# The attention product of a graph kernel as prefix and suffix sums over rows sorted by q

## The chip, the cores and the metric

One core of one Trainium2 chip runs the kernel. The metric is the device time of one execution in microseconds: three runs before the change took 1024.86, 1025.86 and 1026.49 us, median 1025.86.

## What is computed

For 32 graphs `x` of 256 channels by 512 nodes there are two layers. The change is in the first, a graph attention (cut to it):

```python
q = jnp.einsum('c,bcn->bn', wq, x)
k = jnp.einsum('c,bcn->bn', wk, x)
scores = q[:, None, :] + k[:, :, None]
scores = jnp.where(scores > 0, scores, NEG_SLOPE * scores)   # 0.01
att = jax.nn.softmax(scores, axis=-1)
agg = jnp.einsum('bcn,bmn->bcm', x, att)
out = relu(jnp.einsum('oc,bcm->bom', adj, agg) + bm[None, :, None])
x = layernorm(x + out)
```

A score depends on one q and one k alone, and the exponential of a score is the greater of two products, each of a factor of the node and a factor of the output row. The second layer (two similarity matrices over 256 channels, a masked sum, two products, a residual and a layer norm) is computed as before.

## The kernel before

The 32 graphs go through in 16 pairs, and `pipeline` runs a step for p = -2 to 15. In step p the second layer of pair p is computed, the attention of pair q = p + 1 and the first product of pair r = p + 2. Each engine has its program written out in a fixed order, with semaphores between engines; an instruction that waits holds up all that stands behind it on its engine. TensorE (PE) multiplies in f16 with high and low parts, three matmuls for one product (`product`, L290 to L297).

For pair r, `wx_matmuls` (L369) makes, for each of 8 tiles of 128 nodes, adj times x (256 columns), q and k; ACT (`xw_hi_tile`, L668) and DVE (`xw_lo_tile`, L1022) split it into parts. PE turns q and k; k goes out to DRAM as `k_line` (L841) and comes back over all partitions as `a_row` (L277). `t_rows` and `ab_rows` make of it the two factors of each output row, `uv_columns` those of each node. In step p, for pair q, ACT multiplies one factor (`vb_tile`, L628), DVE takes the greater product (`att_tile`, L1063) and ACT and POOL split the 128 x 512 tile (`att_hi_tile`, L636; L1474). PE then does `att_product` (L349): eight tiles, each four times three matmuls of 257 columns; column 257 is the denominator, whose inverse DVE takes (`den`, L1016) and ACT applies (`agg_tile`, L656). `turn_agg` (L359) transposes the result, ACT adds the bias and cuts at zero (`relu_tile`, L661), DVE and POOL add x (L1076, L1493), and a layer norm gives `h`, which is split (L764, L1457) and transposed by DMA (`turn_h`, L246).

PE's order in step p: eight `z` products of pair p (g = 0 to 7), `attention`, `turn_agg`, four `t_product`, three `wx_product` of pair r, `add_transposed` 0 and 1, `norm_rows`, the other `wx_product` with `add_transposed` 2 and 3 between, `v_product` 0, `k_rows`, `v_product` 1 and 2, `turn_k`, `v_product` 3, four `o_product`. POOL's order: eight low parts of attention, two `x_lo` of pair r, `o_power`, two adds of x, `y_rstd`, `r_l`, four low parts of h.

## Time and profile before

| | |
|---|---|
| the three runs, median | 1025.86 us |
| span of the profiled execution, first to last instruction | 1024.5 us |
| PE busy, granted clock | 1003.1 us (98%), 0.999 |
| DVE, ACT, POOL busy | 781.1, 662.1, 386.7 us |
| instructions | 19570 |

The profiled execution has no time of its own beside its span; the median is 1.4 us longer. Busy time of an engine is the sum of its instructions without overlap. PE is matrix multiplication, DVE VectorE, ACT ScalarE, POOL GpSimd, SP the queue for DMAs. The clock of PE is given as a share of 2.4 GHz.

### The profile page before, as it was taken

How to read it: one execution, taken by the hardware profiler on the slowest of the kernel's cores; microseconds unless marked ns; L12 is line 12 of the kernel's file. 1: busy time of each engine (PE TensorE's matmuls, PEld its weight loads, DVE VectorE, ACT ScalarE, POOL GpSimd, SP SyncE). 2: the span in 40 equal slices, each digit the busy share in tenths (PEclk: the TensorE clock that was granted, in tenths of full speed). 3: DMA queues.
4: the chain of work that ended last, by engine and by line, in shares of the span. 5: the costliest groups of instructions: out<-in, count | busy, mean ns of one | idle time of the engine just before them, and what ended most of it. 6: DMA issues, size and time to landing. Idle time of an engine off the chain costs nothing.

```text
span 1024.5 us, 19570 instructions
## 1 busy us (share of the span) xinstructions
PE 1003.1 (98%) x7091; PEld 683.8 (67%) x7091; DVE 781.1 (76%) x2322; ACT 662.1 (65%) x1288; POOL 386.7 (38%) x345
## 2 busy tenths in 40 slices
PE   8899999999999999999999999999999999999997
PEld 5567648576685857768485775848577584866663
DVE  5976877878787787878768787877868777786857
ACT  2767675766767566676766658576675867666524
POOL 0425334262533426253342625325162542514301
PEclk9999999999999999999999999999999999999999
DMA  7010222314031231402213130221413023131211
GB/s 267 1 42 1 42 63 63 83 42 104 12 73 62 61 86 42 104 2 74 71 48 99 42 96 9 65 81 43 104 42 83 23 63 83 42 63 43 42 42 42
DMA packets 85200, 62.66 MB, mean 61 GB/s; under 512 B 64256, under 2 KB 64880, under 8 KB 85104
## 3 DMA queue, kind: packets, MB, share of 16 engines
q1 hardware_dynamic: 84880, 61.35, 21.8%
q8 instruction: 56, 0.92, 0.4%
q14 instruction: 40, 0.33, 0.1%
q10 hardware_dynamic: 224, 0.06, 0.0%
HBM read 28.84 MB, written 16.83 MB: 45 GB/s over the span
## 4 chain that ended last, share of the span: by engine, by line
PE 89%; DVE 5%; ACT 2%; DMA 2%; POOL 1%; issue 1%; SPq 1%; DVEq 0%; ACTq 0%; POOLq 0%
PE bank L294 27%; PE bank L295 27%; PE bank L296 27%; PE bank L494 3%; PE bank L366 3%; PE bank L529 1%; PE bank L301 1%; DMA a_row<-k_line 1%; PE bank L318 1%; DVE y_stat L1084 1%; DMA knobs<-in_sigma 0%; DVE att L1068 0%; POOL att_lo L1457 0%; DMA k_line<-k_out 0%; DVE y L1076 0%
## 5 line engine op out<-in xcount | busy, mean ns | idle before, releaser
L1474 POOL TENSOR_TENSOR att_lo<-att,att_hi 128x512 f16<-128x512 f32 x128 | 149.3, 1167 | 321.8 <-ACT att_hi L639 321.7
L294 PE MATMUL bank<-xw_hi,att_hi 128*128 128x257 f16 x512 | 140.4, 274 | 2.3 <-DVE xw_lo L1026 1.4
L294 PE MATMUL bank<-ht_hi,z_hi 128*128 128x256 f16 x512 | 139.6, 273 | 0.0
L296 PE MATMUL bank<-ht_hi,z_lo 128*128 128x256 f16 x512 | 139.6, 273 | 0.0
L295 PE MATMUL bank<-ht_lo,z_hi 128*128 128x256 f16 x512 | 139.6, 273 | 0.0
L296 PE MATMUL bank<-xw_hi,att_lo 128*128 128x257 f16 x512 | 139.5, 272 | 0.0
L295 PE MATMUL bank<-xw_lo,att_hi 128*128 128x257 f16 x512 | 139.1, 272 | 0.0
L1183 DVE TENSOR_TENSOR z_lo<-bank,z_hi 128x512 f16<-128x512 f32 x128 | 88.2, 689 | 48.3 <-ACT z_hi L717 48.3
L658 ACT ACTIVATE agg_t<-bank,den_inv 128x256 f32<-128x256 f32 x128 | 58.2, 472 | 79.1 <-DVE den_inv L1019 78.6
L1457 POOL TENSOR_TENSOR att_lo<-h,att_hi 128x512 f16<-128x512 f32 x60 | 67.6, 1160 | 104.0 <-DVE t_lo L1209 95.4
L295 PE MATMUL bank<-wvo_lo,ht_hi 128*128 128x512 f16 x256 | 97.0, 379 | 0.0
L296 PE MATMUL bank<-wvo_hi,ht_lo 128*128 128x512 f16 x256 | 97.0, 379 | 0.0
L294 PE MATMUL bank<-wvo_hi,ht_hi 128*128 128x512 f16 x256 | 97.0, 379 | 0.0
L1068 DVE SCALAR_TENSOR_TENSOR att<-a_row,u_col,bank 128x512 f32<-128x512 f32 x120 | 88.7, 739 | 7.2 <-POOL att_lo L1474 7.2
L639 ACT ACTIVATE att_hi<-att 128x512 f16<-128x512 f32 x128 | 80.1, 626 | 21.2 <-DVE att L1068 20.8
L747 ACT ACTIVATE z_hi<-bank 128x512 f16<-128x512 f32 x64 | 37.9, 595 | 81.1 <-PE bank L296 81.1
L717 ACT ACTIVATE z_hi<-bank 128x512 f16<-128x512 f32 x128 | 75.0, 586 | 23.2 <-PE bank L296 23.1
L633 ACT ACTIVATE bank<-b_row,v_col 128x512 f32<-128x512 f32 x120 | 80.7, 680 | 1.1
L1493 POOL TENSOR_TENSOR y<-y,x_in 128x512 f32<-128x512 f32 x32 | 47.2, 1477 | 90.4 <-ACT y L665 90.4
L294 PE MATMUL bank<-wm_hi,x_hi 128*128 128x258 f16 x256 | 70.2, 274 | 2.9 <-DVE xw_lo L1026 1.7
L296 PE MATMUL bank<-wm_hi,x_lo 128*128 128x258 f16 x256 | 69.8, 273 | 0.0
L295 PE MATMUL bank<-wm_lo,x_hi 128*128 128x258 f16 x256 | 69.7, 272 | 0.0
(198 smaller groups left out, 2603.7 us busy)
## 6 DMA issues: line engine op xcount, KB each, us to landing
x_in<-in_x SPq DMA_DIRECT2D x16, 1024.0 KB, 7.2
out_y<-o SPq DMA_DIRECT2D x30, 512.0 KB, 2.9
a_row<-k_line SPq DMA_DIRECT2D x14, 512.0 KB, 4.3
agg_t<-in_wl SPq DMA_DIRECT2D x4, 256.0 KB, 3.8
y<-in_wg SPq DMA_DIRECT2D x1, 1024.0 KB, 9.5
o<-in_wv SPq DMA_DIRECT2D x1, 1024.0 KB, 11.7
h<-in_woT SPq DMA_DIRECT2D x1, 1024.0 KB, 13.7
out_y<-o SPq DMA_DIRECT2D x4, 256.0 KB, 2.0
```

Source lines behind the costliest of these rows:

```text
L294: pe.matmul(dst, ah, bh, start=(i == 0 and first), stop=False, skip_group_check=skip)
L295: pe.matmul(dst, ah, bl, start=False, stop=False, skip_group_check=skip)
L296: last = pe.matmul(dst, al, bh, start=False, stop=(i == n - 1), skip_group_check=skip)
L633: act.activation(vb_of(q, g), b_row[:, j, :], ACT.Copy, scale=v_col[:, j, n:n + 1])\
L639: act.activation(att_hi[:, g // NC, g % NC, :], att[:, g % 2, :], ACT.Copy)\
L658: act.activation(agg_t[:, k // NC, k % NC, :], att_bank(q, k)[:, 0:O], ACT.Copy, scale=den_inv[:, k:k + 1]).then_inc(s["agg_done"], 1)
L717: act.activation(z_hi[:, g, :], bank[g % 4][:], ACT.Copy).then_inc(s["z_hi_done"], 1)
L1068: dve.scalar_tensor_tensor(out=att[:, g % 2, :], in0=a_row[:, j, :], scalar=u_col[:, j, n:n + 1], in1=vb_of(q, g), op0=ALU.mult, op1=ALU.max)\
L1183: dve.tensor_tensor(z_lo[:, g, :], bank[g % 4][:], z_hi[:, g, :], ALU.subtract)\
L1457: pool.tensor_tensor(h_lo[:, k, :], h_of(q)[:, k, :], h_hi[:, k, :], ALU.subtract)\
L1474: pool.tensor_tensor(att_lo[:, n[0], n[1], :], att[:, g % 2, :], att_hi[:, n[0], n[1], :], ALU.subtract).then_inc(s["att_lo_done"], 1)
L1493: pool.tensor_tensor(y[:, k, :], y[:, k, :], x_of(q)[:, k // 2, k % 2, :], ALU.add)\
```

## The change

The attention product, its weights and their splitting are gone: `att_tile`, `att_hi_tile`, `vb_tile`, `att_product`, `den`, `k_rows`, `xw_hi_tile`, `xw_lo_tile`. In their place, for each pair r in step p:

- `wx_product` (now the first work of PE in a step) gives f32 rows `xs`: k, q, 256 columns and a one. PE turns q, and q goes to DRAM and back over all partitions (`q_line`, `q_row`).
- `rank_tile` on DVE counts for each node the nodes with a greater q, ties by index; `count_tile` on ACT counts for each output row the nodes whose sum with its k is positive, by the sum of signs.
- `scatter` on POOL writes the rows of `xs` to DRAM at their ranks (four indirect DMAs of 128 rows a graph), and `load_sorted` on SP reads them back, four neighbours to a partition.
- `first_terms` and `chain` add the weighted rows within a partition, down for one factor and up for the other; `base_sums` on PE (two f32 matmuls with triangles of ones) sums over partitions, and `base_tile` and POOL's `add_base` add that.
- `store_table` writes both sums to DRAM, 513 rows, and `pick` on POOL gathers one row for each output row (again four indirect DMAs a graph).
- In the next step `weights`, `agg_tile` and `combine` weigh and add the two halves and divide by the denominator, and `turn_agg` goes on as before.

`xs`, `q_row`, `sums`, `base` and `picked` exist once, for one pair. `o_norm` moves from DVE to ACT, and `x` is loaded and split a step earlier (`load_x(r + 1)`, `x_hi_tile(r + 1)`, `x_lo_tile(r + 1)`).

PE's order in a step becomes: eight `wx_product` of pair r, `z` 0 to 7 (with `turn_q` after g = 1), `turn_agg`, four `t_product`, `add_transposed` 0 and 1, `norm_rows`, `base_sums` of graph 0, `v_product` 0, `add_transposed` 2, `base_sums` of graph 1, `add_transposed` 3, `v_product` 1 and 2, and the rest as before. DVE's: `weights` and `combine` of graph 0, four `o_stat`, `o_mean`, `weights` and `combine` of graph 1, `z_lo` with ranks 0 to 3 among the last three, the adds and statistics of y with ranks 4 to 7, `sq`, `t_lo`, `neg_g`, two `h`, `t_lo(2)`, `columns_in` 0, `t_lo(3)`, `chain` 0, two `h`, `masked_rows`, `columns_in` 1, `chain` 1, and the rest as before. Steps -2 to 0 have orders of their own, in which pairs 0, 1 and 2 pass through the same stages.

```diff
+            def load_q_row(r):
+                sp.wait_ge(s["q_line_landed"], 16 * r + 16)
+                wait(sp, s["rank_done"], 8 * r)
+                wait(sp, s["count_done"], 8 * r)
+                sp.dma_start(q_row[:].rearrange("p j n -> p (j n)"),
+                             q_line.rearrange("n p -> (n p)").partition_broadcast(P)).then_inc(s["q_row_landed"], 16)
+            def load_sorted(r, j):
+                sp.wait_ge(s[f"scattered{j}"], 64 * r + 64)
+                sp.dma_start(xs[:, j, :, 1:1 + ROW], sorted_rows[j].rearrange("(p i) c -> p i c", i=NC))\
+                    .then_inc(s[f"sorted{j}"], 16)
+                sp.dma_start(q_max[:, j:j + 1], sorted_rows[j][0, 0:1].partition_broadcast(P))\
+                    .then_inc(s[f"sorted{j}"], 16)
+            def store_table(r, j):
+                sp.wait_ge(s["sums_done"], 2 * r + j + 1)
+                wait(sp, s[f"picked{j}"], 64 * r)
+                sp.dma_start(table[j][1:N + 1, 0:HALF].rearrange("(p i) c -> p i c", i=NC), sums[:, j, :, 0:HALF])\
+                    .then_inc(s[f"table_landed{j}"], 16)
+                sp.dma_start(table[j][0:N, HALF:2 * HALF].rearrange("(p i) c -> p i c", i=NC),
+                             sums[:, j, :, HALF:2 * HALF]).then_inc(s[f"table_landed{j}"], 16)
...
+            def step(p, l0, new):
+                if p < 0:
+                    return early(p)
+                q, r = p + 1, p + 2
+                if new:
+                    load_q_row(r)
+                    load_sorted(r, 0)
                 if p >= 1:
                     store(p - 1)
+                if new:
+                    load_sorted(r, 1)
+                if r + 1 in range(PAIRS):
+                    load_x(r + 1)
+                if new:
+                    store_table(r, 0)
+                if l0:
                     turn_h(q)
...
+            def base_sums(r, j):
+                pe.wait_ge(s["chain_step"], 6 * (2 * r + j + 1))
+                up, down = base_banks(r)
+                pe.matmul(up[:, 0:HALF], before[:], sums[:, j, NC - 1, 0:HALF], start=True, stop=True)
+                pe.matmul(down[:, 0:HALF], after[:], sums[:, j, 0, HALF:2 * HALF], start=True, stop=True)\
+                    .then_inc(s["base_mm"], 1)
+            def turn_agg(q):
+                for k in range(4):
+                    j, c = k // 2, slice((k % 2) * P, (k % 2 + 1) * P)
+                    if k % 2 == 0:
+                        pe.wait_ge(s["agg_done"], 8 * q + 4 * j + 4)
+                    for m in range(NC):
+                        last = pe.transpose(turn_bank(q, k)[:, m * P:(m + 1) * P], picked[:, j, m, c], ident[:])
+                    last.then_inc(s["to_mm"], 1)
...
+            def xs_tile(r, k):
+                act.wait_ge(s["wx_mm"], 8 * r + k + 1)
+                if k % NC == 0:
+                    wait(act, s["chain_step"], 6 * (2 * r - 1 + k // NC))
+                act.activation(xs[:, k // NC, k % NC, 0:OW], wx_bank(r, k)[:, 0:OW], ACT.Copy)\
+                    .then_inc(s["xs_done"], 1)
+            def q_line_out(r):
+                act.wait_ge(s["q_out_mm"], r + 1)
+                wait(act, s["q_line_landed"], 16 * r)
+                act.activation(q_out[0:2 * NC, :], q_bank(r)[0:2 * NC, 0:P], ACT.Copy).then_inc(s["q_out_done"], 1)
+                act.wait_ge(s["q_out_done"], r + 1)
+                wait(act, s["q_row_landed"], 16 * r)
+                act.dma_start(q_line, q_out[0:2 * NC, :]).then_inc(s["q_line_landed"], 16)
...
+            def count_tile(r, k):
+                j, n = k // NC, k % NC
+                if k == 0:
+                    act.wait_ge(s["q_row_landed"], 16 * r + 16)
+                if n == 0:
+                    wait(act, s["row_at_done"], 2 * r - 1 + j)
+                wait(act, s["count_done"], 8 * r + k - 1)
+                act.activation(act_junk[:, k % 2, :], q_row[:, j, :], ACT.Sign, bias=xs[:, j, n, 0:1],
+                               accum_out=count[:, k:k + 1]).then_inc(s["count_done"], 1)
...
+            def first_terms(r, j):
+                act.wait_ge(s["uv_done"], 2 * r + j + 1)
+                wait(act, s[f"table_landed{j}"], 32 * r)
+                act.activation(sums[:, j, 0, 0:HALF], xs[:, j, 0, 2:2 + HALF], ACT.Copy, scale=u_col[:, j, 0:1])
+                act.activation(sums[:, j, NC - 1, HALF:2 * HALF], xs[:, j, NC - 1, 2:2 + HALF], ACT.Copy,
+                               scale=v_col[:, j, NC - 1:NC]).then_inc(s["first_done"], 1)
...
+                act.wait_ge(s["weight_done"], 2 * q + j + 1)
+                act.activation(picked[:, j, n, 0:O], picked[:, j, n, 0:O], ACT.Copy,
+                               scale=weight[:, j, n, 0:1]).then_inc(s["agg_scaled"], 1)
...
+                elif new:
+                    for k in range(8):
+                        xs_tile(r, k)
+                        agg_tile(q, k)
+                    z_hi_tile(0)
+                    z_hi_tile(1)
+                    q_line_out(r)
+                    for g in range(2, 5):
+                        z_hi_tile(g)
+                    for k in range(3):
+                        z_hi_tile(5 + k)
+                        count_tile(r, k)
+                    count_tile(r, 3)
+                else:
+                    if l0:
+                        for k in range(8):
+                            agg_tile(q, k)
+                    for g in range(8):
+                        z_hi_tile(g)
+                if l0:
                     for k in range(4):
                         relu_tile(q, k)
                 if p > 0:
+                    for k in range(4):
+                        o_norm(p - 1, k)
+                t_hi_tile(0)
+                t_hi_tile(1)
+                if at(p, 0):
+                    q_line_out(r)
+                if new:
+                    for k in range(0 if at(p, 0) else 4, 8):
+                        count_tile(r, k)
+                t_hi_tile(2)
+                if new:
+                    uv_columns(r, 0)
+                    first_terms(r, 0)
+                t_hi_tile(3)
+                if l0:
                     h_hi_tile(0)
                     h_hi_tile(1)
+                if new:
+                    base_tile(r, 0)
+                v_hi_tile(0)
+                if new:
+                    uv_columns(r, 1)
+                    first_terms(r, 1)
+                    ab_columns(r)
+                if l0:
                     h_hi_tile(2)
                     h_hi_tile(3)
                 exp_tile(0)
                 if new:
+                    base_tile(r, 1)
                 exp_tile(1)
                 k_scale()
                 v_hi_tile(1)
                 v_hi_tile(2)
+                if r + 1 in range(PAIRS):
+                    x_hi_tile(r + 1, 0)
                 for j in range(2):
                     act.wait_ge(s["kt_mm"], 2 * p + j + 1)
                     act.activation(kt_hi[:, j], halves[4 + j], ACT.Copy).then_inc(s["kt_hi_done"], 1)
+                if r + 1 in range(PAIRS):
+                    x_hi_tile(r + 1, 1)
...
+            def rank_tile(r, k):
+                j, n = k // NC, k % NC
+                if k == 0:
+                    dve.wait_ge(s["q_row_landed"], 16 * r + 16)
+                if n == 0:
+                    wait(dve, s["rank_at_done"], 2 * r - 1 + j)
+                wait(dve, s["rank_done"], 8 * r + k - 1)
+                dve.scalar_tensor_tensor(out=junk[:, k % 2, :], in0=q_row[:, j, :], scalar=xs[:, j, n, 1:2],
+                                         in1=ties[:, (NC - 1 - n) * P:(2 * NC - 1 - n) * P],
+                                         op0=ALU.subtract, op1=ALU.is_gt,
+                                         accum_out=rank[:, k:k + 1]).then_inc(s["rank_done"], 1)
...
+            def chain(r, j):
+                done = 6 * (2 * r + j)
+                dve.wait_ge(s["first_done"], 2 * r + j + 1)
+                for n in range(3):
+                    up, down = n + 1, NC - 2 - n
+                    if n > 0:
+                        dve.wait_ge(s["chain_step"], done + 2 * n - 1)
+                    dve.scalar_tensor_tensor(out=sums[:, j, up, 0:HALF], in0=xs[:, j, up, 2:2 + HALF],
+                                             scalar=u_col[:, j, up:up + 1], in1=sums[:, j, up - 1, 0:HALF],
+                                             op0=ALU.mult, op1=ALU.add).then_inc(s["chain_step"], 1)
+                    if n > 0:
+                        dve.wait_ge(s["chain_step"], done + 2 * n)
+                    dve.scalar_tensor_tensor(out=sums[:, j, down, HALF:2 * HALF], in0=xs[:, j, down, 2:2 + HALF],
+                                             scalar=v_col[:, j, down:down + 1],
+                                             in1=sums[:, j, down + 1, HALF:2 * HALF],
+                                             op0=ALU.mult, op1=ALU.add).then_inc(s["chain_step"], 1)
...
+            def combine(q, k):
+                j, n = k // NC, k % NC
+                dve.wait_ge(s["agg_scaled"], 8 * q + k + 1)
+                if n == 0:
+                    dve.wait_ge(s["weight_done"], 2 * q + j + 1)
+                dve.scalar_tensor_tensor(out=picked[:, j, n, 0:O], in0=picked[:, j, n, HALF:HALF + O],
+                                         scalar=weight[:, j, n, 1:2], in1=picked[:, j, n, 0:O],
+                                         op0=ALU.mult, op1=ALU.add).then_inc(s["agg_done"], 1)
...
+            def scatter(r, j):
+                cols = slice(NC * j, NC * j + NC)
+                pool.wait_ge(s["rank_done"], 8 * r + 4 * j + 4)
+                wait(pool, s[f"scattered{j}"], 64 * r)
+                pool.tensor_copy(rank_at[:, cols], rank[:, cols]).then_inc(s["rank_at_done"], 1)
+                pool.wait_ge(s["rank_at_done"], 2 * r + j + 1)
+                wait(pool, s[f"sorted{j}"], 32 * r)
+                for n in range(NC):
+                    pool.indirect_dma_start(sorted_rows[j], bass.IndirectOffsetOnAxis(rank_at[:, NC * j + n:NC * j + n + 1], 0),
+                                            xs[:, j, n, 1:1 + ROW], None).then_inc(s[f"scattered{j}"], 16)
...
+            def add_base(r, j):
+                pool.wait_ge(s["base_done"], 2 * r + j + 1)
+                for n in range(NC):
+                    last = pool.tensor_tensor(sums[:, j, n, :], sums[:, j, n, :], base[:, j, :], ALU.add)
+                last.then_inc(s["sums_done"], 1)
+            def pick(r, j):
+                pool.wait_ge(s[f"table_landed{j}"], 32 * r + 32)
+                pool.wait_ge(s["row_at_done"], 2 * r + j + 1)
+                if r == 0:
+                    pool.wait_ge(s["table_edges"], 64)
+                else:
+                    pool.wait_ge(s["to_mm"], 4 * r - 2 + 2 * j)
+                for n in range(NC):
+                    pool.indirect_dma_start(picked[:, j, n, :], None, table[j],
+                                            bass.IndirectOffsetOnAxis(row_at[:, NC * j + n:NC * j + n + 1], 0))\
+                        .then_inc(s[f"picked{j}"], 16)
...
+                if new and p > 0:
+                    scatter(r, 0)
+                if l0:
+                    y_odd_adds(q)
+                    y_power(q)
+                if new and p > 0:
+                    scatter(r, 1)
+                r_power(p)
+                if new:
+                    if at(p, 0):
+                        scatter(r, 0)
+                        scatter(r, 1)
+                    rows(r, 0)
+                    rows(r, 1)
+                    add_base(r, 0)
+                if l0:
+                    h_lo_tile(q, 0)
+                    h_lo_tile(q, 1)
+                if new:
+                    pick(r, 0)
+                if l0:
+                    h_lo_tile(q, 2)
+                    h_lo_tile(q, 3)
+                if new:
+                    add_base(r, 1)
+                if r + 1 in range(PAIRS):
+                    x_lo_tile(r + 1, 0)
+                if new:
+                    pick(r, 1)
+                if r + 1 in range(PAIRS):
+                    x_lo_tile(r + 1, 1)
```

## Rows read from the trace of the kernel before

**Rows 1.** The page: busy us, share of the span and instructions of each engine.
```profile
PE 1003.1 (98%) x7091; PEld 683.8 (67%) x7091; DVE 781.1 (76%) x2322; ACT 662.1 (65%) x1288; POOL 386.7 (38%) x345
```
**Rows 2.** Stretches: us, busy (instructions) of PE, PEld, DVE, ACT, POOL, clock, DMA, GB/s.
```profile
161.29:221.44 60.15, 60.15 (x437) 41.49 (x436) 46.52 (x140) 40.76 (x79) 24.57 (x21) 1.00 0.23 62
...
402.52:462.68 60.16, 60.16 (x438) 41.46 (x436) 46.52 (x140) 40.76 (x79) 24.57 (x21) 1.00 0.22 63
```
**Rows 3.** PE in order of time, start and us: fusing, attention product, tail of a step.
```profile
29.36 3.60 PE L331 MATMUL bank<-h,o 128*128 128x512 f32 x8
...
512.06 0.27 PE L294 MATMUL bank<-xw_hi,att_hi 128*128 128x257 f16 x1
...
522.67 2.02 PE L366 MATMUL bank<-ident,agg_t 128*128 128x128 f32 x16
...
545.45 0.38 PE L294 MATMUL bank<-wvo_hi,ht_hi 128*128 128x512 f16 x1
...
559.27 0.38 PE L294 MATMUL bank<-ht_hi,ul_hi 128*128 128x512 f16 x1
```
**Rows 4.** DMA: pieces of the chain of waits, then issues with median us to landing.
```profile
365.19 4.04 DMA k_line<-k_out
...
369.25 4.26 DMA a_row<-k_line
...
out_y<-o SPq DMA_DIRECT2D x30, 512.0 KB, 2.9
a_row<-k_line SPq DMA_DIRECT2D x14, 512.0 KB, 4.3
...
out_y<-o SPq DMA_DIRECT2D x4, 256.0 KB, 2.0
```
**Rows 5.** Single lines, duration ns min/median/max: what issuing holds a queue.
```profile
L841 ACTq DMA_DIRECT2D k_line<-k_out x14: 269/270/535, 122.7 to 907.0; - x14
...
L250 SPq DMA_TRANSPOSE ht_hi<-att_hi x15: 1322/1323/2774, 121.2 to 957.1; - x15
...
L253 SPq DMA_TRANSPOSE ht_lo<-att_lo x15: 1912/1955/2906, 124.3 to 963.8; - x15
...
L1496 POOL TENSOR_TENSOR y_var<-y_mv,eps x16: 201/202/205, 65.8 to 950.5; 128x4 f32<-128x4 f32 x16
```
**Rows 6.** DVE in order of time; then lines of DVE and POOL.
```profile
529.23 0.26 DVE L1194 SCALAR_TENSOR_TENSOR vb<-bank,ident 128x128 f32<-128x128 f32 x1
...
536.24 0.35 DVE L1226 TENSOR_SCALAR neg_gs<-neg_g,c_grav 128x2 f32<-128x2 f32 x2
...
547.23 1.67 DVE L1278 SCALAR_TENSOR_TENSOR a_l<-a_g,s_g,a_l 128x256 f32<-128x256 f32 x4
...
560.14 0.74 DVE L1068 SCALAR_TENSOR_TENSOR att<-a_row,u_col,bank 128x512 f32<-128x512 f32 x1
560.79 0.68 DVE L1183 TENSOR_TENSOR z_lo<-bank,z_hi 128x512 f16<-128x512 f32 x1
...
L1068 DVE SCALAR_TENSOR_TENSOR att<-a_row,u_col,vb x8: 737/752/2208, 32.2 to 49.5; 128x512 f32<-128x512 f32 x8
...
L1076 DVE TENSOR_TENSOR y<-y,x_in x32: 691/941/1480, 60.8 to 946.8; 128x512 f32<-128x512 f32 x32
...
L1493 POOL TENSOR_TENSOR y<-y,x_in x32: 1269/1474/1718, 61.6 to 947.4; 128x512 f32<-128x512 f32 x32
...
L1485 POOL TENSOR_TENSOR x_lo<-x_in,x_hi x28: 2127/2132/2221, 94.6 to 877.3; 128x1024 f16<-128x1024 f32 x28
...
L1457 POOL TENSOR_TENSOR att_lo<-h,att_hi x60: 1152/1160/1166, 119.7 to 962.6; 128x512 f16<-128x512 f32 x60
```
**Rows 7.** PE in order of time: ends of the start's stages; last, the chain's piece.
```profile
21.14 0.27 PE L296 MATMUL bank<-wm_hi,x_lo 128*128 128x258 f16 x1
...
72.16 0.39 PE L294 MATMUL bank<-ht_hi,ul_hi 128*128 128x512 f16 x1 [0.74 <-DVE ht_lo L1171]
...
139.29 0.38 PE L296 MATMUL bank<-ht_hi,ul_lo 128*128 128x512 f16 x1
...
943.94 1.86 PE bank L366 x16
```
**Rows 8.** A wait in the start, and stretches with columns as in rows 2.
```profile
47.65 0.27 PE L294 MATMUL bank<-xw_hi,att_hi 128*128 128x257 f16 x1 [1.44 <-DVE xw_lo L1026]
...
44.00:48.00 4.00, 2.56 (x10) 1.01 (x9) 3.93 (x13) 2.94 (x6) 1.31 (x2) 1.00 0.00 0
...
1018.00:1020.00 2.00, 0.00 (x0) 0.00 (x0) 1.93 (x6) 0.81 (x1) 0.73 (x2) 1.00 0.35 131
1020.00:1024.50 4.50, 0.00 (x0) 0.00 (x0) 0.98 (x5) 0.81 (x1) 0.73 (x2) 0.70 0.47 175
```

More of the change, by code:

```diff
@@ L27 @@
 F16 = mybir.dt.float16
+U32 = mybir.dt.uint32
 ALU = mybir.AluOpType
@@ L76, in build @@
         exponent = sb("exponent", [4])
-        shift = sb("shift", [1])
+        before, after = sb("before", [P]), sb("after", [P])
+        ties = sb("ties", [7 * P])
         bias_m = sb("bias_m", [OC])
@@ L131, in build @@
         kt_hi, kt_lo = t_hi[:, 0:2], t_lo[:, 0:2]
-        h_hi, h_lo = att_hi[:, 0], att_lo[:, 0]
         o = sb("o", [2 * OC, N])
@@ new lines, in early @@
+                        xs_tile(0, k)
+                    return
+                q_line_out(0)
+                u_hi(0)
+                for k in range(8):
+                    count_tile(0, k)
+                wvo_raw_row(0)
+                for j in range(2):
+                    uv_columns(0, j)
+                    first_terms(0, j)
+                ab_columns(0)
+                wvo_raw_row(1)
+                base_tile(0, 0)
+                base_tile(0, 1)
+                u_hi(1)
+                wvo_raw_row(2)
@@ new lines, in early @@
+                for k in range(8):
+                    xs_tile(1, k)
+                q_line_out(1)
+                for k in range(8):
+                    count_tile(1, k)
+                for k in range(8):
+                    agg_tile(0, k)
+                for k in range(4):
+                    relu_tile(0, k)
+                wvo_raw_row(3)
+                for d in range(DC):
+                    act.wait_ge(s["ht_mm"], d + 1)
+                    act.activation(ht_of(0)[0][:, :, d, :], bank[d][:].rearrange("p (k n) -> p k n", k=4), ACT.Copy).then_inc(s["ht_hi_done"], 1)
@@ L1121, in early @@
                 gram_scales(0)
-                t_rows(0)
                 u_lo(0)
+                for k in range(8):
+                    rank_tile(0, k)
                 dve.wait_ge(x_landed(1), x_count(1))
@@ new lines, in step @@
+                    constants()
+                    chain(1, 1)
+                    for g in range(3, 8):
+                        z_lo_tile(g)
+                    wvo_lo_tiles()
+                elif l0:
+                    weights(q, 0)
+                    for k in range(4):
+                        combine(q, k)
+                    for k in range(4):
+                        o_stat_tile(p - 1, k)
+                    o_mean(p - 1)
+                    weights(q, 1)
+                    for k in range(4, 8):
+                        combine(q, k)
+                    z_lo_tile(0)
+                    z_lo_tile(1)
+                    o_shifts(p - 1)
+                    for g in range(2, 5):
+                        z_lo_tile(g)
+                    for g in range(5, 8):
+                        if new:
+                            rank_tile(r, g - 5)
+                        z_lo_tile(g)
+                    if new:
+                        rank_tile(r, 3)
+                else:
+                    for g in range(8):
+                        z_lo_tile(g)
+                        if g == 0:
+                            for k in range(4):
+                                o_stat_tile(p - 1, k)
+                            o_mean(p - 1)
+                    o_shifts(p - 1)
@@ L1338, in step @@
+                if at(p, 0):
+                    for j in range(2):
+                        weights(q, j)
+                        for k in range(4 * j, 4 * j + 4):
+                            combine(q, k)
+                if l0:
                     for k in (0, 2):
```

880 lines of the change are left out of this document (347 added, 533 removed).

## The prediction, made before the change was run

> **What bounds the kernel now.** I read the busy line of the page first: PE is busy for 1003.1 of 1024.5 us, no other engine for over 781 [rows 1]. An average over stages with different limits can mislead, so the table of stretches comes next, cut at the transposes of each step. A step takes 60.15 us, of which PE is busy for 60.15, DVE for 46.5, ACT for 40.8, POOL for 24.6, all at clock 1.00 [rows 2]. So PE sets the pace, without a gap. The part that the change removes is one stretch of it: 96 matmuls from 512.06 to the transposes at 522.67, 10.6 us [rows 3]. That, and no more, is what 98% busy has to give per step.
>
> **What PE keeps.** Out go the 10.6 us and some 0.35 of spreads; in come one transpose (0.1) and four f32 matmuls of 257 columns. Eight f32 matmuls of 512 columns take 3.60 us, 0.45 each [rows 3]; half of that four times is 0.9. PE work falls to about 50.2 us a step. If PE still set the pace, thirteen steps would return 130 us.
>
> **What takes its place.** Before, each row of attention was made from data two steps ahead, with slack. Now a pair's whole sort, sum and gather is one chain of waits through DRAM, POOL and back: `xs`, `q_row`, `sums`, `base` and `picked` exist once, and in the next step ACT does `agg_tile` of this pair ahead of `z_hi_tile(1)` and of `q_line_out` of the next pair. So the chain closes on itself: from one `q_line_out` to the next it passes through every stage, and its length is the step's period. I add it up by durations of like instructions; where several run in a row I take the spacing, not the duration of one.
>
> The price of one indirect DMA on POOL, X, stands in no row. From below: ACT holds its queue for 0.27 us to issue `k_line`, POOL's smallest operation is 0.20. From above: SP's transposes, which like a gather of 128 rows make many pieces from one instruction, hold it for 1.32 and 1.96 us [rows 5]. I take X = 1.3, by the transposes' lower row, and keep 0.35 and 1.95. The landing of the last gather I take as 2.0, as of a 256 KB store [rows 4].
> Of this price the Trainium skill ("DMA: Bandwidth & Descriptors", section "Anatomy of one DMA — SWDGE (gpsimd) path") calls descriptor generation small and puts most of some 2 us into the completion. By it the sum would come out near the rival with X = 0.35, 1088 us; no run here shows it yet.
>
> From `q_line_out` of pair r in step p, us:
> - q_line to DRAM 4.0, q_row back 4.3 (the same two transfers were made for k) [rows 4]: 8.3
> - four `rank_tile` at 0.65, among three `z_lo` at 0.6 [rows 6]: 4.4, at 12.7
> - POOL: `rank_at` 0.3, scatter of graph 0, 4X = 5.2: at 18.2
> - POOL, queued behind the scatter: two `y_odd` adds at 1.48 [rows 6]: 3.0, at 21.2
> - DVE: last `y_stat` 0.6, `y_mean` 0.5, ranks 6 and 7: 2.4, at 23.6. Then the scatter of graph 1 runs on POOL until 29, and `r_power` and PE's `norm_rows` wait behind it.
> - DVE: `sq`, `t_lo` twice, `neg_g`, two `h`, ACT's `t_hi(2)`, `t_lo(2)`, `neg_gs`: 5.3, at 28.9 (in the old trace the stretch runs from 529.2 to 536.6, with two more `h`, 0.9, and waits of 1.3 us [rows 6])
> - `columns_in`, `uv`, `first_terms`, `t_hi(3)` on ACT, `t_lo(3)` on DVE: 0.2 + 0.4 + 0.8 + 1.5 + 0.6 = 3.5, at 32.4
> - `chain(r, 0)`: six of 257 columns at 0.42 [rows 6]: 2.5; `base_sums` 0.7; `base_tile` 0.8: at 36.4
> - POOL `add_base(r, 0)`: four of 514 columns at 1.48: 5.9, at 42.3; table stored, 2.9 [rows 4], with two `h_lo` beside it: at 45.2; `pick` 4X: at 50.4
> - POOL: the other two `h_lo`, 1.16 each [rows 6]: at 52.7; `add_base(r, 1)` 5.9; store 2.9 with an `x_lo` of 2.1 beside it: at 61.5; `pick` 4X: at 66.7; landing 2.0, with the last `x_lo` beside it: at 68.7
> - next step: `weights` 0.6; then four times `xs_tile` 0.4 and `agg_tile` 0.45 with PE's `wx_product` 4 to 7, which waited for that `x_lo`: 3.6; `z_hi` 0 and 1: 1.2; copy of q: 0.4. At 74.5.
>
> So the period is 74.5 us, of which 12X is indirect issue. PE's own way round is not the longer one: base_sums of graph 1 come about 43 us after `q_line_out`; the tail of the step from `v_product(1)` takes 13.8 us in the old trace [rows 3], so PE is through at 58 and waits for POOL's `x_lo` from then. The loads of sorted rows (about 4.3 by `a_row`'s row) lie beside the DVE work above. POOL's sum is 15.2 us kept (24.6 less eight `att_lo` at 1.17 [rows 6]) + 11.9 of `add_base` + 0.8 + 16X = 48.7 of the 74.5; DVE loses some 17 us and gains 20, ACT stays about even. None fills the period: it is the order that costs.
>
> **Start and end.** The first pairs run the chain with nothing to hide it. `wx` of pair 0 ends at 21.2 [rows 7]. Then q out and back to 30.4; ranks; two scatters (10.4) to 44; landing and sorted rows to 50; columns and chains to 54; base and `add_base` of both graphs to 64.5; two picks to 75, landing 77, combine and transposes to 83. The y adds sit on POOL behind the scatters of pair 1 (until 85.8), so `h` is ready near 92 and z starts near 95; before, at 72.2 [rows 7]. Step 0 repeats it for pair 1 (base sums 102, two `add_base` and two `x_lo` to 119, picks to 131, transposes at 138) and pair 2 (`q_row` at 152.5, ranks 165, base sums 188, last gather 214). The first regular `q_line_out`, in step 1, is at 221. Its place before, the end of z(1), was 139.5 [rows 7]: 82 us lost.
> At the end, step 14 has no new pair: from its gather to its transposes some 12 us, and from there to the end 80.6, as before (943.9 to 1024.5 [rows 7]).
> Sum: 221 + 12 × 74.5 + 68.7 + 12 + 80.6 = 1276. The execution with this profile spans 1024.5 and the median of the runs is 1025.9; with the 1.4 around it, **1278 us**.
>
> **Rivals.**
> - *Cheap indirect issue* (X = 0.35). X stands 12 times in each of 12 loops, 12 times more on the way to step 14, and some 46 times in the start: about 200 X in all. 1278 − 0.95 × 200 = 1088. For it: the 0.27 of ACT's issue. Against it: the transposes' rows, and that POOL is the slower engine in like rows (a y add takes it 1.48, DVE 0.69 at best [rows 6]).
> - *Dear indirect issue* (X = 1.95): 1278 + 0.65 × 200 = 1408. For it, DVE operations with two SBUF inputs are held up by POOL now (0.74 to 2.2 us for one form [rows 6]), and the new chain, combine and `add_base` are all of that kind.
> - *The clock falls.* PE now stands idle for over 5 us between `wx_product` 3 and 4. In the old trace the clock is 1.00 from 1018 to 1020, with no matmul, and 0.70 from there to the end [rows 8]: it comes down to the lower of its two levels, 1.2 GHz, when PE stays idle. At half rate the 24 matmuls of `wx` 4 to 7 (0.11 apart) and the 9 of z(0) and z(1) (0.215 apart) take 2.6 + 1.9 us more, all in the loop: 12 × 4.5 = 54, 1332 us. A gap of 1.44 us in the start did not lower it [rows 8], so only the long gaps can cost.
> The Trainium skill says the same way ("TensorE: Matmul & The Clock Gate", section "What's actually happening"): throttled is the default, activity releases it. By that rule the time is this rival's; the old trace agrees for its last microseconds only.
> - *Faster: the chain is hidden and PE stays the bound.* If the chain shrank below 50.2 us, steps would take that, in 12 loops and the way to step 14: 1278 − 13 × 24.3 = 962 us. It decides at a period of about 55 us, where 13 × 19.4 makes up the 252 us to the old time and the start's 82 are paid back. For it: PE's freed 10 us are sure. Against it: even at X = 0.35 the period is 63.1, and the other pieces have rows; eight more us would have to be counted twice.
> - *No change*: needs a period within 0.2 us of that point.
>
> **How the numbers follow.** Forecast 1278 with chance 0.41; falling clock 1332: 0.18; cheap issue 1088: 0.19; dear issue 1408: 0.12; faster 962: 0.08; no change: 0.02. Slower holds 0.90 of it. The range runs from the cheap to somewhat past the dear issue, where clock and contention add up: 1080 to 1430; it leaves the faster cases and the far tail outside. A change of 0.2% (2 us) is about what a measurement of this kernel can tell from none.
>
> **What would show it.** Stretches of a step should be near 74 us with PE busy for about 50; POOL's indirect issues near 1.3 us each; PE's longest waits should end with POOL's `x_lo` and with `xs_tile`, ACT's with DVE's `weights`, and the chain of waits should run over POOL and DMA rather than PE. I am wrong if the step's period is below 60 us: then some stage lies beside others that I put in a row. I am wrong in the size if X lies outside 1.0 to 1.6, or if `add_base` takes far from 1.48.

## The result and the profile after

The changed kernel takes 1482.99 us (1480.00 to 1486.35), the kernel before 1025.68 in the same runs: a ratio of 1.446, interval 1.444 to 1.449. Slower, as forecast, but 205 us beyond the predicted 1278 and outside the range. The profiled execution spans 1482.2 us at a mean granted clock of 0.83.

The page of the changed kernel, busy time by engine, and PE's granted clock in 40 slices:

```profile
PE 1013.2 (68%) x5637; PEld 612.0 (41%) x5637; DVE 978.1 (66%) x2434; ACT 663.8 (45%) x1478; POOL 665.2 (45%) x673
...
PEclk9768768879797887978878797888869788796999
```

PE is busy for as long as before [rows 1] with 1454 matmuls fewer: part of the rest ran at the lower clock. No engine fills the span. So the order of the work is read next, on POOL, through which each stage of the loop passes. One regular loop of the changed kernel, POOL in order of time (start, us, what; in brackets the idle time before it and what ended it):

```profile
617.76 0.19 POOL L1486 CAST rank_at<-rank 128x4 uint32<-128x4 f32 x1 [16.26 <-DVE junk L1069]
...
622.80 1.00 POOL L1490 DMA_INDIRECT sorted_rows<-xs,rank_at  x1 [0.30 <-issue]
624.10 0.97 POOL L1490 DMA_INDIRECT sorted_rows<-xs,rank_at  x1 [0.30 <-issue]
625.09 2.51 POOL L1526 TENSOR_TENSOR y<-y,x_in 128x512 f32<-128x512 f32 x2
...
644.61 4.61 POOL L1505 TENSOR_TENSOR sums<-sums,base 128x514 f32<-128x514 f32 x4 [6.76 <-ACT base L699]
649.18 2.44 POOL L1471 TENSOR_TENSOR h_lo<-h,h_hi 128x512 f16<-128x512 f32 x2
655.50 1.07 POOL L1517 DMA_INDIRECT picked<-table,row_at  x1 [3.88 <-DMA table<-sums]
...
660.36 2.27 POOL L1471 TENSOR_TENSOR h_lo<-h,h_hi 128x512 f16<-128x512 f32 x2
662.59 4.58 POOL L1505 TENSOR_TENSOR sums<-sums,base 128x514 f32<-128x514 f32 x4
667.13 2.11 POOL L1540 TENSOR_TENSOR x_lo<-x_in,x_hi 128x1024 f16<-128x1024 f32 x1
673.57 0.96 POOL L1517 DMA_INDIRECT picked<-table,row_at  x1 [4.33 <-DMA table<-sums]
...
677.35 0.95 POOL L1517 DMA_INDIRECT picked<-table,row_at  x1 [0.30 <-issue]
...
706.20 0.19 POOL L1486 CAST rank_at<-rank 128x4 uint32<-128x4 f32 x1 [16.55 <-DVE junk L1069]
```

From one `rank_at` of graph 0 to the next it is 88.4 us here; over twelve loops, by the graph 1 `rank_at` from 281.4 to 1328.5, 87.3. An indirect DMA is mostly 0.95 to 1.07 us busy and 0.30 to the next; X, the time from one to the next, has a median of 1.26 for the gathers and 1.33 for the scatters. Cut at POOL's marks, with the prediction's ledger (its list of stages) beside it (the last column is the run e13, below):

| from, to | predicted | changed kernel | e13 |
|---|---|---|---|
| `rank_at` 0 to `add_base` 0 | 23.7 | 26.8 | 24.6 |
| `add_base` 0 to first pick of graph 0 (add, store) | 8.8 | 10.9 | 10.2 |
| that to the first pick of graph 1 | 16.3 | 18.1 | 16.9 |
| four picks | 5.2 | 4.7 | 4.8 |
| last pick to the next `rank_at` 0 | 20.5 | 27.9 | 20.2 |
| sum | 74.5 | 88.4 | 76.6 |

The first piece is long here by one late scatter, with 1.9 us of idle time ahead of it; the mean over twelve loops is 25.7. The largest excess, 7.4 us, lies behind the last pick. What PE did there begins on DVE. Its four `k_tiles` operations of that loop, which make the matrix that PE's `turn_k` turns, in order of time:

```profile
659.85 10.87 DVE L1313 SCALAR_TENSOR_TENSOR a_l<-a_g,s_g,a_l 128x256 f32<-128x256 f32 x4
```

PE's longest groups of waits over the whole span (us in total, times, longest us):

```profile
PE bank L375 <- DVE sums L1099: 157.0, 29, 27.9
PE bank L544 <- DVE a_l L1313: 100.0, 15, 7.9
PE bank L331 <- POOL r_l L1547: 57.1, 13, 4.4
```

And PE in order of time where the second of these ends, in the same loop:

```profile
669.98 1.97 PE L544 MATMUL bank<-ident,a_l 128*128 128x128 f32 x8 [7.91 <-DVE a_l L1313]
```

Four operations that took 1.67 together before [rows 6] take 10.87. In 14 steps one of them, up to 9.8 us long, ends just behind POOL's unbroken run (`h_lo`, `add_base`, `x_lo`), which here goes from 660.36 to 669.2. `turn_k`, the last v and the o products, then wx and z of the next pair stand behind it on PE, and DVE comes to the weights of graph 1, the first work on the last gather, only behind its part of the o products, the weights of graph 0 and the statistics of o. That gather was issued at 677.35 and landed at 681.0; DVE starts here, without idle time ahead:

```profile
688.16 0.13 DVE L1109 TENSOR_TENSOR den_part<-picked,ab 128x8 f32<-128x8 f32 x1
```

So PE's tail, not the gather, decides in the changed kernel. The clock in the same loop (us, PE busy with instructions, granted clock, DMA share, GB/s):

```profile
634.00:636.00 2.00, 0.00 (x0) 0.50 0.33 120
...
642.00:644.00 2.00, 2.00 (x5) 0.50 0.52 138
...
654.00:656.00 2.00, 2.00 (x9) 0.50 1.15 219
...
668.00:670.00 2.00, 0.02 (x1) 0.50 0.79 272
...
672.00:674.00 2.00, 2.00 (x6) 0.50 0.00 0
...
692.00:694.00 2.00, 2.00 (x6) 0.50 0.02 6
```

Four times in a loop PE is granted 1.2 GHz and works at half rate: behind its waits for `r_l` (4.4 us) and `base_sums` 0 (3.1), behind `base_sums` 1 (5.2), behind the held `k_tiles` (7.9), and behind `turn_q`'s wait for `xs` (3.1). And the table's store, beside the row it was priced by (KB each, median us to landing):

```profile
table<-sums SPq DMA_DIRECT2D x64, 514.0 KB, 5.2
...
out_y<-o SPq DMA_DIRECT2D x30, 512.0 KB, 4.4
```

Two such stores, 1 MB, make one table; `out_y` took 2.9 before [rows 4]. Three suspects, then: the hold (a DVE operation kept back by POOL's run), the clock, the bytes.

### The profile page after: what moved, and what is told of

Its sections match the earlier page's. It is cut to its first block, busy times and chain, and to the rows that moved or that the text cites. A ratio compares the mean times of both kernels' runs of the same rounds, so it can differ in the third digit from the quotient of the medians.

```text
span 1482.2 us, 17258 instructions
## 1 busy us (share of the span) xinstructions
PE 1013.2 (68%) x5637; PEld 612.0 (41%) x5637; DVE 978.1 (66%) x2434; ACT 663.8 (45%) x1478; POOL 665.2 (45%) x673
## 4 chain that ended last, share of the span: by engine, by line
issue 35%; POOL 31%; PE 12%; DMA 10%; DVE 8%; ACT 2%; SPq 1%; POOLq 0%; DVEq 0%; ACTq 0%
DMA table<-sums 9%; POOL sums L1505 8%; POOL sorted_rows L1490 7%; POOL picked L1517 6%; PE bank L324 3%; PE bank L325 3%; PE bank L326 3%; POOL y L1526 2%; DVE a_l L1313 2%; POOL x_lo L1540 2%; POOL h_lo L1471 2%; POOL o_rstd L1479 1%; POOL r_l L1547 1%; SPq L260 1%; DVE sums L1099 1%
## 5 line engine op out<-in xcount | busy, mean ns | idle before, releaser
L1505 POOL TENSOR_TENSOR sums<-sums,base 128x514 f32<-128x514 f32 x128 | 147.5, 1183 | 126.8 <-ACT base L699 126.8
L1517 POOL DMA_INDIRECT picked<-table,row_at x128 | 124.4, 972 | 163.7 <-DMA table<-sums 134.2
L1490 POOL DMA_INDIRECT sorted_rows<-xs,rank_at x128 | 134.5, 1051 | 43.6 <-issue 30.0
L1313 DVE SCALAR_TENSOR_TENSOR a_l<-a_g,s_g,a_l 128x256 f32<-128x256 f32 x64 | 153.0, 2449 | 1.1
L375 PE MATMUL bank<-sums,before 128*128 128x257 f32 x64 | 37.7, 691 | 157.8 <-DVE sums L1099 157.0
L755 ACT ACTIVATE z_hi<-bank 128x512 f16<-128x512 f32 x128 | 74.5, 598 | 116.4 <-PE bank L326 115.7
L1069 DVE SCALAR_TENSOR_TENSOR junk<-q_row,xs,ties 128x512 f16<-128x512 f32 x128 | 92.1, 739 | 16.3 <-DMA q_row<-q_line 16.3
L1094 DVE SCALAR_TENSOR_TENSOR sums<-xs,u_col,sums 128x257 f32<-128x257 f32 x96 | 60.4, 629 | 63.4 <-ACT sums L681 63.4
L705 ACT ACTIVATE picked<-picked,weight 128x256 f32<-128x256 f32 x128 | 62.7, 503 | 80.7 <-DVE weight L1118 80.7
L666 ACT ACTIVATE act_junk<-q_row,xs 128x512 f16<-128x512 f32 x128 | 90.6, 712 | 10.0 <-DMA q_row<-q_line 10.0
L646 ACT ACTIVATE xs<-bank 128x258 f32<-128x258 f32 x128 | 48.2, 379 | 76.9 <-PE bank L326 76.9
```

What stands on the lines that cost most here:

```text
L666: act.activation(act_junk[:, k % 2, :], q_row[:, j, :], ACT.Sign, bias=xs[:, j, n, 0:1], accum_out=count[:, k:k + 1]).then_inc(s["count_do ...
L705: act.activation(picked[:, j, n, 0:O], picked[:, j, n, 0:O], ACT.Copy, scale=weight[:, j, n, 0:1]).then_inc(s["agg_scaled"], 1)
L755: act.activation(z_hi[:, g, :], bank[g % 4][:], ACT.Copy).then_inc(s["z_hi_done"], 1)
L1069: dve.scalar_tensor_tensor(out=junk[:, k % 2, :], in0=q_row[:, j, :], scalar=xs[:, j, n, 1:2], in1=ties[:, (NC - 1 - n) * P:(2 * NC - 1 - ...
L1313: last = dve.scalar_tensor_tensor(out=a_l[:, j, c, :], in0=a_g[:, j, c, :], scalar=s_g[:, k:k + 1], in1=a_l[:, j, c, :], op0=ALU.mult, op1 ...
L1490: pool.indirect_dma_start(sorted_rows[j], bass.IndirectOffsetOnAxis(rank_at[:, NC * j + n:NC * j + n + 1], 0), xs[:, j, n, 1:1 + ROW], Non ...
```

## The experiments

Times are medians; "loop" is the mean of twelve, as above (87.3 in the changed kernel).

**The hold alone.** The scaled a_l goes to PSUM, so that `k_tiles` has one input outside SBUF.

```
-  act.activation(a_l[:, k // 2, k % 2, :], a_l[...], ACT.Copy,
+  act.activation(halves[4 + k // 2][:, k % 2, :], a_l[...], ACT.Copy,
...
-  scalar=s_g[:, k:k + 1], in1=a_l[:, j, c, :],
+  scalar=s_g[:, k:k + 1], in1=halves[4 + j][:, c, :],
```

> Only the scaled a_l that k_tiles adds now lies in PSUM; the work is the same. In the changed kernel one of the four k_tiles operations of each step lasts up to 9.8 us and ends when POOL's run of h_lo, add_base and x_lo ends. Theory A (a DVE operation with both inputs in SBUF is held until POOL pauses, and this is the longest wait of PE's tail): every k_tiles operation at 0.45 to 0.6 us, PE's wait ahead of turn_k under 1 us instead of 7.9, o_products through about 10 us earlier; then the second x_lo behind the picks and the fallen clock decide, so the next q_line_out comes 3 to 6 us earlier: 1400 to 1445 us. Rival B (the hold is hidden, because the next step waits for the last gather anyway): the hold goes and the time stays at 1475 to 1485 us.

1406.31 us, loop 81.8. `k_tiles` in this run (mean ns of one, before the idle time):

```profile
L1313 DVE SCALAR_TENSOR_TENSOR a_l<-a_g,s_g,bank 128x256 f32<-128x256 f32 x64 | 26.5, 475 | 6.9 <-ACT bank L791 6.9
```

Against 2449 ns on average in the changed kernel. Theory A: the hold was on the path, 77 us of the excess.

**What ends the hold.** Back in the changed kernel, POOL waits for each of its own `h_lo`, `add_base` and `x_lo` before the next.

```
+  pool.wait_ge(s["h_lo_done"], 4 * (q - 1) + k + 1)
...
+  pool.wait_ge(s["sums_done"], 4 * (2 * r + j) + n + 1)
...
+  pool.wait_ge(s["x_lo_done"], 2 * pair + j + 1)
```

> The changed kernel in which POOL waits for each of its own h_lo, add_base and x_lo operations before it starts the next, so that its runs of 9 us have short pauses; no other engine's work is changed. Theory A (a DVE operation with all operands in SBUF waits for POOL's next pause, however short): no k_tiles operation over about 2 us, PE's wait ahead of turn_k under 2.5 us instead of 7.9, and a time near the first experiment's 1406, plus POOL's pauses: 1400 to 1430 us. Rival (the hold ends only when POOL waits for another engine or a DMA): the hold of 9.8 us stays, 1480 to 1500 us.

1443.20 us, loop 84.1: 13 above the expected range, but the long hold is gone. The 2.3 us a loop that it is behind the first experiment lie in POOL's own stretch: from `add_base` 0 to the first pick of graph 1 it takes 31.4 instead of 29.1 (means of twelve loops), while the piece behind the last pick is 22.2 to 22.3 in both. `k_tiles` by line:

```profile
L1313 DVE SCALAR_TENSOR_TENSOR a_l<-a_g,s_g,a_l 128x256 f32<-128x256 f32 x64 | 59.6, 992 | 0.9
```

and PE's wait for them is at most 2.0 us (the group of waits, columns as above):

```profile
PE bank L544 <- DVE a_l L1313: 17.7, 14, 2.0
```

A pause of 0.08 us (median) between two operations lets DVE in. It was POOL's unbroken run that held it.

**The bytes.** The down half of the table is stored for the first pair alone.

```
+  if r == 0:
       sp.dma_start(table[j][0:N, HALF:2 * HALF]..., sums[:, j, :, HALF:2 * HALF])
```

> The changed kernel without the store of the down half of the table for all pairs but the first (the gathered down sums are old): 514 KB for a graph instead of 1028. Theory (the prediction priced half of the bytes): landing 2.9 us instead of 5.2, as out_y's 512 KB in the kernel before; each loop loses about 3 us on POOL's path: 1440 to 1450 us. Rival (the price is the row pieces or a busy DMA, not the bytes): landing over 4.5, 1470 to 1485 us.

1454.85 us, loop 85.3, landing 4.0: between the two. From the end of `add_base` to the first pick it is 4.4 us instead of 6.4 for graph 0 (means of twelve loops); the 2.9 that the prediction had is not reached with the same bytes, so some of the price is not the bytes. For graph 1 nothing is won, 6.7 instead of 6.3: here the hold caught another operation, once in each of 14 steps (DVE by line):

```profile
L1293 DVE TENSOR_TENSOR deg_l<-deg_l,r_l 128x4 f32<-128x4 f32 x16 | 98.6, 6161 | 0.0
```

An operation of 128x4 that takes 0.16 us otherwise. Faster picks had moved POOL's run ahead of `k_tiles`, onto the degrees. On ACT, `x_hi` stands behind the tile that needs them, and POOL's `x_lo`, ahead of the picks of graph 1, waits for `x_hi` (POOL's group of waits, columns as above):

```profile
POOL x_lo L1541 <- ACT x_hi L799: 57.6, 13, 4.4
```

**The table in pieces.** Row group by row group behind each `add_base`.

```
+  for n in range(NC):
+      sp.wait_ge(s["sums_done"], 4 * (2 * r + j) + n + 1)
+      sp.dma_start(table[j][1:N + 1, 0:HALF]...[:, n, :], sums[:, j, n, 0:HALF])
+      sp.dma_start(table[j][0:N, HALF:2 * HALF]...[:, n, :], sums[:, j, n, HALF:2 * HALF])
```

> The table is stored row group by row group behind each add_base operation, eight DMAs of 131 KB instead of two of 514 KB. Theory (the store of 1 MB costs its bytes, 5.2 us, and stands on POOL's path): the last piece lands about 2.5 us after the last add_base, the first pick of graph 0 starts some 3 us earlier, the loop of 87.2 us loses about 3.5: 1430 to 1440 us. Rival (the landing is a price for each transfer or for the short rows, whatever the bytes): pick waits as long as now, 1475 to 1490 us.

1455.47 us, loop 85.2, end of `add_base` to pick 4.2 for graph 0 but 6.65 for graph 1: 2 us a loop instead of the expected 3.5, with deg_l held, as above.

**POOL's and ACT's order.** On the first experiment, `x_lo_tile(r + 1, 1)` is put ahead of `pick(r, 1)` (e3), and then `z_hi_tile(0)`, `z_hi_tile(1)` and `q_line_out(r)` ahead of the eight `agg_tile` (e4).

```
   x_lo_tile(r + 1, 0)
+  x_lo_tile(r + 1, 1)
...
   pick(r, 1)
-  x_lo_tile(r + 1, 1)
```

> The first experiment, and POOL does both x_lo ahead of the last pick, in the time in which it waits for the table. Theory A: PE runs from turn_k through wx_product 7 without a long gap; the last gather's landing and weights(1) then decide the next q_line_out, 6 us earlier than in the changed kernel: about 1400 us, and less than the first experiment by 10 to 40 us. Rival B (the last gather decides in any case): no difference to the changed kernel, 1475 to 1485 us.

```
   for k in range(8):
       xs_tile(r, k)
-      agg_tile(q, k)
   z_hi_tile(0)
   z_hi_tile(1)
   q_line_out(r)
+  for k in range(8):
+      agg_tile(q, k)
```

> The third experiment, and ACT sends q out ahead of the eight agg_tile. By the prediction's ledger (the trip of q through DRAM, 8.3 us, stands on the path): q leaves some 7 us earlier and the loop is shorter by about as much, about 1310 us. Rival (the ranks wait for DVE's z_lo, which stand behind weights and combine, and q is back before them): 0 to 2 us a loop, 1375 to 1400 us.

1398.83 us (loop 81.0) and 1384.11 (79.95). The first is the expected time, but only 7 below the first experiment, not 10 to 40: that one had come lower than its middle. The second is the rival's: 1.0 us a loop, so q's trip through DRAM lies beside DVE's `z_lo`, behind which the ranks stand.

**Pieces on top of e4**, with the l half of `degrees` (deg_l2 to s_l) ahead of `a_g_tile`:

```
   a_l_tiles()
+  degrees_l()
   a_g_tile(0)
```

> The fourth experiment (k_tiles from PSUM, x_lo first, q_line first) with the table in pieces and the l half of the degrees ahead of a_g_tile. In the second experiment, table in pieces alone, the held operation was deg_l (128x4, 6.75 us instead of 0.16), not k_tiles. Theory (any DVE operation with two SBUF inputs is held until POOL pauses, whatever its size, and the store's bytes are on the path): no DVE operation of the stretch is held over 2 us, picks start 2 to 4 us earlier in each loop: 1330 to 1356 us. Rival (eight issues for each table hold up SP's queue and give the gain back): 1375 to 1390 us.

1498.14 us, loop 88.5, a miss, 114 above e4. The hold had moved to the next operation (DVE by line):

```profile
L1305 DVE TENSOR_SCALAR deg_g<-deg_g 128x4 f32<-128x4 f32 x16 | 114.8, 7174 | 0.6
```

With one tensor input, but all of it in SBUF. Dodging the hold operation by operation did not work here; where POOL's run begins relative to DVE's stretch decides.

**The start's queue.** On the changed kernel, in SP's part of the start:

```
   store_table(0, 0)
+  store_table(0, 1)
   load_q_row(1)
-  store_table(0, 1)
```

> The changed kernel with one SP issue moved: in the start, the second table of pair 0 is stored ahead of the load of pair 1's q_row. Theory (SP's queue held the table 12 us behind the wait for q): POOL's second pick near 77 instead of 87, the end 7 to 11 us earlier, 1472 to 1476 us. Rival (pair 1's ranks decide the start): 1480 to 1484 us.

1481.34 us, the rival: the picks end at 80 instead of 92, but the ranks of pair 1 come at 88.

**The clock.** Matmuls without use, into a bank that is free at that point, in PE's waits.

```
+  def keep_busy(b, count):
+      for _ in range(count):
+          pe.matmul(bank[b][:], ul_hi[:, 0, 0:P], wvo_hi[:, 0, :], start=True, stop=True)
```

On e4, 80 of them (e6); on the changed kernel, 102 (e10), 68 without those ahead of `turn_k` (e11).

> The fourth experiment, and in PE's four longest waits of a step (z 4, norm_rows, both base_sums) 80 matmuls without use of 0.215 us each, a little shorter than each wait. Theory (the fallen clock lengthens base_sums and the tail on the path): clock 1.00 through the step, base_sums 1.1 us instead of 2.2, the loop shorter by 1 to 3 us: 1345 to 1371 us instead of 1384. Rival (what runs at half rate lies beside POOL's work): 1380 to 1388 us.

> The changed kernel with matmuls without use in PE's longest waits of a step (14 ahead of turn_q, 18 ahead of norm_rows, 13 and 23 ahead of the base_sums, 34 ahead of turn_k, 0.215 us each at full clock), and nothing else. Theory (the clock that falls in these waits costs 3 to 4.5 us of each loop, in base_sums 0 and in PE's tail from turn_k to z): clock near 1.00, 1425 to 1440 us. Rival (the gain of 50 us needs the fourth experiment's other order): 1465 to 1485 us.

> The tenth experiment without the 34 matmuls ahead of turn_k. In its trace the higher clock brings k_tiles ahead of POOL's run (639.9 against 642.1 us), so nothing is held in most steps, but the 34 matmuls themselves stand where the hold's wait was. Theory (the hold and the clock are one loop of causes: the late base_sums push k_tiles into POOL's run, and the hold lets the clock fall): without them PE's tail follows at once, some 5 to 8 us of each loop, until POOL's second x_lo and the last gather decide: 1340 to 1370 us. Rival (x_lo and the last gather decide already): 1405 to 1425 us.

1334.19 us (loop 76.0, clock 0.955), 1424.74 (82.6) and 1436.63 (84.0). In e6 the clock is worth 4 us a loop, more than expected; e10 came at the lower end of its theory. e11 missed: in these runs the 14 matmuls ahead of `turn_q` stood on the path themselves (in e12, below, the last `xs` is there at 655.1 and z(1) ends at 656.6, and `turn_q` comes 3 us later), and the longest wait was now the one for `x_lo`, up to 8.3 us. With 28 matmuls in that wait and none ahead of `turn_q`:

```
-  keep_busy(4, 14)
   turn_q(r)
...
+  elif k == 4:
+      pe.wait_ge(s["o_done"], 4 * p)
+      keep_busy(4, 28)
   wx_product(r, k)
```

> The eleventh experiment with the same move of its matmuls, and nothing else on the changed kernel. Theory (the higher clock alone also removes the hold, since k_tiles then comes ahead of POOL's run, and the 14 matmuls stood on the path for 3 us): a period of 78 to 80.5 us instead of 85.5, 1355 to 1385 us. Rival (the last x_lo and the last gather decide whatever PE's clock is): over 1420 us.

1383.80 us, loop 79.3. Nothing but the clock was kept up, and the hold went as well, save in one step. `k_tiles` by line:

```profile
L1325 DVE SCALAR_TENSOR_TENSOR a_l<-a_g,s_g,a_l 128x256 f32<-128x256 f32 x64 | 36.0, 624 | 1.0
```

In a regular loop of this run, DVE's `k_tiles` and then POOL's `h_lo`, in order of time:

```profile
707.40 1.67 DVE L1325 SCALAR_TENSOR_TENSOR a_l<-a_g,s_g,a_l 128x256 f32<-128x256 f32 x4
```
```profile
709.98 2.29 POOL L1483 TENSOR_TENSOR h_lo<-h,h_hi 128x512 f16<-128x512 f32 x2
```

At full clock `base_sums` come earlier and `k_tiles` ends before POOL's run begins. The fallen clock is what pushed it into the run.

**All three terms out**, in the changed kernel's order: PSUM, pauses, half of the table and e11's matmuls (e12), then with e14's (e13).

> The changed kernel with its three late terms taken out together: k_tiles from PSUM and POOL's pauses (no hold), the matmuls without use as in the eleventh experiment (clock up), and half of the table's store (the down half is stored for the first pair alone). POOL's order and ACT's order stay those of the changed kernel, on which the prediction's ledger stands. Theory (these three are what the ledger lacked): a period of 74 to 77 us instead of 87.2, 1310 to 1350 us, above the predicted 1278 by what the start and the end took longer. Rival (something else in the order is missing): a period of 80 us or more, 1390 us or more.

> The twelfth experiment with the 14 matmuls ahead of turn_q taken out and 28 put ahead of wx_product(4), where PE waits 6.6 us for x_lo. In the twelfth's trace the 14 ended after turn_q could have run (z(1) done near 656, turn_q near 659.5), and the clock had fallen in the wait for x_lo. Theory (hold, clock and table bytes are what the ledger lacked): a period of 74 to 77 us, 1320 to 1350 us. Rival (the order itself takes longer than the ledger): a period over 79 us, over 1370 us.

e12 missed, with its rival's time: 1404.31 us (loop 81.9), burdened by the same 14 matmuls, and with the clock down behind a wait of 6.6 us for `x_lo`. e13 changes both, and what each gave was not separated: 1345.84, loop 76.9, as its theory. POOL in order of time, from the last pick of a loop on:

```profile
625.07 0.95 POOL L1532 DMA_INDIRECT picked<-table,row_at  x1 [0.30 <-issue]
...
646.19 0.19 POOL L1500 CAST rank_at<-rank 128x4 uint32<-128x4 f32 x1 [16.62 <-DVE junk L1082]
...
670.75 5.23 POOL L1519 TENSOR_TENSOR sums<-sums,base 128x514 f32<-128x514 f32 x4 [5.76 <-ACT base L712]
...
680.90 1.07 POOL L1532 DMA_INDIRECT picked<-table,row_at  x1 [2.33 <-DMA table<-sums]
```

From these marks comes the last column of the table. DVE now waits for the last gather, as the prediction had it:

```profile
628.82 0.17 DVE L1122 TENSOR_TENSOR den_part<-picked,ab 128x8 f32<-128x8 f32 x1 [2.60 <-DMA picked<-table,row_at]
```

The three terms are 10.4 of the 12.8 us a loop, although e13 also carries the pauses, which lengthen an `add_base` from 4.6 to 5.1. They don't add: the hold alone is 5.4, the clock alone 8.0 with most of the hold in it, half of the bytes 2.0 with a new hold in it. No version here came near the kernel before; the fastest, e6, is 30% slower.

## Why the prediction was wrong, step by step

Of the 206 us between the ledger's 1276 and the 1482.2 of the profile, 12 × 12.76 = 153 lie in the loops, 36 in the start (the first regular `rank_at` at 269.3, by the ledger at 233.7), 17 at the end.

- *That the chain sets the period, closed over one pair's buffers*: right in that no engine fills the loop. But its last link, the gather, decides only with the three terms out (e13), whose stages come within 1.4 us each of the ledger's, in part by errors that cancel: the last gather lands in 3.8 us instead of 2.0, `add_base` is shorter.
- *X = 1.3*: right in size, 1.26 and 1.33. In part this was luck, as it came from the transposes of another engine's queue. Cheap (0.35) and dear (1.95) issue both fall. The Trainium skill calls descriptor generation small ("DMA: Bandwidth & Descriptors", section "Anatomy of one DMA — SWDGE (gpsimd) path"); for these gathers of 128 rows the trace has 0.95 to 1.07 us of POOL each, and the measurement decides.
- *q's trip of 8.3 us on the path*: wrong, and near by luck. The piece from `q_line_out` to `rank_at` came out as 13.6 for 12.7, but of other parts. q_row is back at 609.6, before the ranks' turn at 611.1, and `z_lo` decides (e4).
- *`add_base` at 1.48*: 1.15 measured from one to the next; 2.6 us a loop too much, which hid a part of the other errors.
- *Table store 2.9*: a mis-sized term. Two DMAs of 514 KB were priced by a row of [rows 4] for 512 KB. The later of the two took 5.4 (median), twice in the loop.
- *"PE's own way round is not the longer one"*: the step that failed. It put `base_sums` 1 at 43 us and added the old trace's 13.8 of tail [rows 3], at full clock and with DVE free. Measured from `q_line_out` (604.2), `base_sums` 1 start at 49.4, the tail ends at 76.5 instead of 58 and wx at 82, for the two reasons of the runs: the hold and the clock. So the loop closed over PE, 7 us behind the last gather's landing, and not over the gather.
- *The held operation had its row.* A DVE operation of the same kind, with all operands in SBUF, took 0.74 to 2.2 us before [rows 6]; the prediction named it under dear issue, as an uncertainty of X, and not as what nine us of POOL's work in one run would do to a single operation. POOL's order was priced for POOL alone.
- *The clock rival* was right in kind and wrong in place and size: 4.5 us a loop behind a gap between wx 3 and 4. It fell in the waits for `r_l`, `base_sums`, `turn_k` and `turn_q`; kept up, it gave back 8.0, most of the hold included. Between wx 3 and 4 it falls in runs with the hold out, as in e12. That a wait of 1.44 us had not lowered it [rows 8] says nothing of two longer ones one behind the other. The Trainium skill ("TensorE: Matmul & The Clock Gate", section "What's actually happening") has throttled as the default; 0.50 granted behind each of these waits agrees.
- *The start*: the ledger had the ranks of pair 1 ready by 75. In the trace its q leaves at 78.1, since `wx_product` of pair 1 stands on PE behind `fuse_row(2)`, which runs from 66.1 to 71.7, and the ranks end at 88.9. No run moved that product; e13 brings only 8 of the 36 us back. What the end's 17 consist of was not tried.

## What to carry to other kernels

A chain of stages priced one by one holds only as long as the engines beside it stay out of its way: for each stage ask which engine's work falls into the same microseconds, above all a run of POOL operations beside DVE operations on SBUF. A kernel that stops being bound by PE can lose PE's clock too (0.83 on average here, 0.999 before), so every matmul in the new chain is to be priced at both levels, and each wait that it makes longer can start the next. And a DMA is priced by all bytes of its stage, not by the nearest single transfer.

## What the hardware showed

- A DVE operation with all its operands in SBUF waited for POOL's whole run, up to 9.8 us, whatever its size (128x256 or 128x4); with one operand in PSUM it ran in 0.48. The Trainium skill ("SBUF — State Buffer", section "SBUF: two separate sides") has whichever of the two engines starts first hold the ports that they share for its whole instruction, with the other blocked. The blocking agrees; but the longest single POOL operation in that run took 2.1, and the hold lasted through seven operations without a pause between them. Waits of POOL on its own semaphore, with pauses of 0.08 us, ended it.
- POOL's indirect DMAs did not do this: ranks on DVE stayed at 0.73 to 0.74 us while the scatters were issued.
- A gather of 128 rows of 2 KB costs POOL 1.26 us from one to the next (median), and lands 3.7 us after its issue (median), not the 2.0 assumed.
